# Moving the window loads of the first tiles to ScalarE's DMA queue, and low weights from PSUM copies

## What was changed

SP no longer loads the windows of tiles 0 and 1. ScalarE issues those of tile 0 before its first item, once the second pair load of tile 0 has landed, and those of tile 1 after its rounding at place 3 of round 0, once the stores of tile 1 are done. ScalarE copies `stage_back` and the rounded weights `w_hi` into PSUM banks, and VectorE's fold and its subtraction (in five pieces instead of one) read those copies. TensorE warms up before the low weights are ready and waits for them after.

```diff
+SECOND_LOADS_AT = (0, 3)
...
+        w_copies = [y[0], y[1], y[2], h[1], h[2]]
+
+        def pieces(weights, n):
+
+            many = len(SPLITS) // len(w_copies)
+            return weights[:, many * n:many * n + many, :, :].rearrange("p k c n -> p (k c n)")
...
             store_x(0)
             load_pairs(0)
-            load_windows(0, 0)
-            load_windows(0, 1)
-            store_x(1)
-            load_windows(0, 2)
-            load_pairs(1)
-            load_windows(0, 3)
-            store_x(2)
-            load_pairs(2)
-            for k in range(LOADS):
-                load_windows(1, k)
+            for t in (1, 2):
+                store_x(t)
+                load_pairs(t)
...
             act.wait_ge(s_weights, 16 * 6)
+            act.activation(z_psum[:, 0, :], stage_back.rearrange("p k n -> p (k n)"), ACT.Copy).then_inc(s_w_back, 1)
             act.activation(w_hi[:, :, :, :], stage[:, :, :, :], ACT.Copy).then_inc(s_w_hi, 1)
...
             load_others(act, 0, 0)
+            act.wait_ge(s_w_hi, 2)
+            for n, copy in enumerate(w_copies):
+                act.activation(copy[:, :], pieces(w_hi[:, :, :, :], n).bitcast(F32), ACT.Copy).then_inc(s_w_copy, 1)
+            act.wait_ge(s_xs[0][1], 16)
+            for k in range(LOADS):
+                load_windows(act, 0, k)
             for r, place in PLACES:
                 item = item_at(r, place)
                 if item and is_split(item[0], item[2]):
                     round_z(*item)
+                if (r, place) == SECOND_LOADS_AT:
+                    act.wait_ge(s_xx, 128)
+                    for k in range(LOADS):
+                        load_windows(act, 1, k)
...
-            dve.tensor_tensor(folded, folded, stage_back, ALU.add).then_inc(s_w_ready, 1)
+            dve.wait_ge(s_w_back, 1)
+            dve.tensor_tensor(folded, folded, z_psum[:, 0, :].rearrange("p (k n) -> p k n", n=P),
+                              ALU.add).then_inc(s_w_ready, 1)
             dve.wait_ge(s_w_hi, 2)
-            dve.tensor_tensor(w_lo[:, :, :, :], stage[:, :, :, :], w_hi[:, :, :, :].bitcast(F32),
-                              ALU.subtract).then_inc(s_w_ready, 1)
...
+            for n, copy in enumerate(w_copies):
+                dve.wait_ge(s_w_copy, n + 1)
+                dve.tensor_tensor(pieces(w_lo[:, :, :, :], n), pieces(stage, n), copy[:, :],
+                                  ALU.subtract).then_inc(s_w_lo, 1)
+            dve.wait_ge(s_w_lo, len(w_copies))
...
-            pe.wait_ge(s_w_ready, 4)
+            pe.wait_ge(s_w_ready, 3)
             pe.wait_ge(s_dense_weights, 16 * 7)
             pe.wait_ge(s_xx, 64)
             warm_up(WARM_PRODUCTS)
+            pe.wait_ge(s_w_lo, len(w_copies))
```

More of the change, by code:

```diff
@@ L234, in cin_tower @@
         s_w_hi = sem("s_w_hi")
+        s_w_back = sem("s_w_back")
+        s_w_copy = sem("s_w_copy")
+        s_w_lo = sem("s_w_lo")
         s_w_ready = sem("s_w_ready")
@@ L310, in load_others, with load_windows @@
                             ).then_inc(s_xs[t % 2][g], 16)
+        def load_windows(queue, t, k):
+            if t >= 2:
+                queue.wait_ge(s_z, POS[2, t - 2, LC // GC * (k + 1) - 1] + 1)
+            queue.dma_start(xb[:, t % 2, LC * k:LC * k + LC, :].rearrange("p c n -> p (c n)"),
+                            rows_of(t, LC * k, (N, P), (1, LC * N))).then_inc(s_xb[t % 2][k], 16)
         @block.sync
@@ L329, in load_pairs @@
                 load_copies(sp, t, 1)
[L331 to L335, removed]
             sp.dma_start(ids[:, :], t_["ids"]).then_inc(s_ids, 16)
@@ L367, in _ @@
                     for k in range(LOADS):
-                        load_windows(r + 1, k)
+                        load_windows(sp, r + 1, k)
                 if r + 3 < TILES:
@@ L543, in _ @@
             folded = w_whole[:, 0:L0_GROUPS, :, :].rearrange("p g c n -> p (g c) n")
-            dve.tensor_tensor(folded, folded, stage_back, ALU.add).then_inc(s_w_ready, 1)
+            dve.wait_ge(s_w_back, 1)
+            dve.tensor_tensor(folded, folded, z_psum[:, 0, :].rearrange("p (k n) -> p k n", n=P),
+                              ALU.add).then_inc(s_w_ready, 1)
             dve.wait_ge(s_w_hi, 2)
-            dve.tensor_tensor(w_lo[:, :, :, :], stage[:, :, :, :], w_hi[:, :, :, :].bitcast(F32),
-                              ALU.subtract).then_inc(s_w_ready, 1)
             dve.tensor_scalar(stage_rest[:, 1, :], w_rest[:, :].bitcast(F32), bias[:, 3:4], None,
                               ALU.mult).then_inc(s_w_ready, 1)
-            dve.wait_ge(s_w_ready, 3)
+            dve.wait_ge(s_w_ready, 2)
             dve.scalar_tensor_tensor(w_rest[:, :], stage_rest[:, 0, :], bias[:, 4:5], stage_rest[:, 1, :],
                                      ALU.mult, ALU.add).then_inc(s_w_ready, 1)
-            dve.wait_ge(s_w_ready, 4)
+            for n, copy in enumerate(w_copies):
[3 more added lines that the diff above has]
+            dve.wait_ge(s_w_lo, len(w_copies))
             behind = None
```

## What the kernel has to compute

```python
e = jnp.stack([tbl_0[ids[:, 0]], ..., tbl_31[ids[:, 31]]], axis=1)      # 512 x 32 x 16
# per layer i:
z = (x0[:, :, None, :] * h[:, None, :, :]).reshape(B, F * G, E)
y = jax.nn.relu(jnp.einsum('oc,bce->boe', Ws[i], z) + bs[i][None, :, None])
# layers 0 and 1: x_keep, h = first and second half of y; layer 2: x_keep = y
# the sums over E of all x_keep, joined to dense_ctx, then
h = jnp.maximum(h @ W_top1 + b_top1, 0.0)
h = jnp.maximum(h @ W_top2 + b_top2, 0.0)
y = h @ W_top3
```

## Baseline

| what | value |
|---|---|
| median of 3 runs | 516.07 us (514.75 to 516.25) |
| the profiled execution | 514.85 us, span 513.0 us |
| TensorE (PE) busy | 481.8 us, 94% |
| VectorE (DVE) busy | 434.8 us, 85% |
| GpSimd (POOL) busy | 397.6 us, 77% |
| ScalarE (ACT) busy | 259.6 us, 51% |
| DMA | 102.86 MB, mean 200 GB/s |
| chain that ended last | PE 86%, POOL 5%, DMA 4% |

### Profiler output for the unedited kernel

One profiled execution on the slowest core, in us unless ns is written; L12 is line 12 of the kernel. 1 busy time (PEld: TensorE's weight loads), 2 busy tenths in 40 slices (PEclk: granted clock), 3 DMA queues, 4 the chain that ended last, 5 costly groups with the idle time before them and its releaser, 6 DMA issues.

```text
span 513.0 us, 5149 instructions
## 1 busy us (share of the span) xinstructions
PE 481.8 (94%) x1678; PEld 304.6 (59%) x1678; DVE 434.8 (85%) x412; ACT 259.6 (51%) x316; POOL 397.6 (77%) x241
## 2 busy tenths in 40 slices
PE   0488899999999999999999999999999999999996
PEld 0244465656666676665666676566666666566664
DVE  0478898989898998989898998979898997987881
ACT  1142646555546548455555556455555546555441
POOL 5777498989989798979989896979989563737550
PEclk9998999999999999999999999999999999999998
DMA  8688977756656566656676565656656653440000
GB/s 277 203 280 295 386 266 227 263 216 213 235 177 256 194 195 222 249 192 224 232 232 217 169 236 191 234 193 208 234 176 259 199 187 152 146 182 0 1 1 0
DMA packets 35758, 102.86 MB, mean 200 GB/s; under 512 B 6002, under 2 KB 18546, under 8 KB 27411
## 3 DMA queue, kind: packets, MB, share of 16 engines
q1 hardware_dynamic: 31138, 100.78, 54.8%
q0 software_dynamic: 4096, 1.06, 2.4%
q10 hardware_dynamic: 496, 0.69, 0.4%
HBM read 97.26 MB, written 5.24 MB: 200 GB/s over the span
## 4 chain that ended last, share of the span: by engine, by line
PE 86%; POOL 5%; DMA 4%; issue 2%; ACT 2%; SPq 1%; DVE 0%; DVEq 0%; ACTq 0%
PE y L593 39%; PE y L586 14%; PE y L587 14%; PE y L605 14%; POOL xg L380 5%; DMA xb<-xx 2%; DMA xg<-in_table,idx 1%; PE top L644 1%; PE top L622 1%; PE top L638 1%; DMA xx<-xg 1%; PE y L611 1%; PE top L619 1%; ACT zh L410 1%; ACT h L433 0%
## 5 line engine op out<-in xcount | busy, mean ns | idle before, releaser
L387 POOL TENSOR_TENSOR zl<-z,zh 128x1024 fp32r<-128x1024 f32 x108 | 257.7, 2395 | 70.5 <-ACT zh L410 69.4
L496 DVE TENSOR_TENSOR z<-xb,h 128x1024 f32<-128x1024 f32 x209 | 246.6, 1211 | 5.7 <-ACT h L433 3.2
L593 PE MATMUL y<-z,w_whole 128*128 128x512 f32 x512 | 239.4, 595 | 3.0 <-DVE z L496 2.2
L410 ACT ACTIVATE zh<-z 128x1024 fp32r<-128x1024 f32 x113 | 119.6, 1058 | 140.1 <-DVE z L496 131.9
L380 POOL DMA_INDIRECT xg<-in_table,idx x128 | 139.3, 1088 | 28.3 <-issue 26.4
L593 PEld LDWEIGHTS y<-z,w_whole 128*128 128x128 f32 x512 | 96.5, 190 | 82.7 <-issue 71.7
L586 PE MATMUL y<-zh,w_hi 128*128 128x512 f32 x320 | 133.3, 417 | 4.3 <-ACT zh L410 4.3
L605 PE MATMUL y<-zl,w_hi 128*128 128x512 f32 x320 | 129.6, 495 | 0.0
L587 PE MATMUL y<-zh,w_lo 128*128 128x512 f32 x320 | 125.4, 392 | 0.0
L605 PEld LDWEIGHTS y<-zl,w_hi 128*128 128x128 f32 x320 | 60.6, 190 | 45.3 <-issue 37.9
L511 DVE TENSOR_TENSOR zl<-z_psum,zh 128x1024 fp32r<-128x1024 f32 x47 | 57.4, 1222 | 31.2 <-ACT zh L410 31.0
(11 more groups left out here) (48 smaller groups left out, 133.8 us busy)
## 6 DMA issues: line engine op xcount, KB each, us to landing
xb<-xx SPq DMA_DIRECT2D x64, 1024.0 KB, 5.2
xs<-xx SPq DMA_DIRECT2D x31, 512.0 KB, 5.2
xy<-xx SPq DMA_DIRECT2D x32, 256.0 KB, 4.6
xx<-xg SPq DMA_DIRECT2D x31, 128.0 KB
xg<-in_table,idx POOLq DMA_INDIRECT x128, 3.8
z<-in_w_split SPq DMA_DIRECT2D x1, 1280.0 KB, 6.4
wt<-in_wt SPq DMA_DIRECT2D x2, 512.0 KB, 8.8
xx<-xg SPq DMA_DIRECT2D x31, 32.0 KB
```

Source lines behind the costliest of these rows:

```text
L387: pool.tensor_tensor(zl_of(layer, t, g), z_of(layer, t, g), zh_of(layer, t, g).bitcast(F32), ALU.subtract).then_inc(s_zl_pool, 1)
L410: act.activation(zh_of(layer, t, g), z_of(layer, t, g), ACT.Copy).then_inc(s_zh, 1)
L496: dve.tensor_tensor(z_of(layer, t, g), many, one.unsqueeze(1).broadcast_to([P, GC, N]), ALU.mult).then_inc(s_z, 1)
L593: step = pe.matmul(acc, w_whole[:, n, j, :], zs[:, j, :], start=opens and j == 0, stop=ends and j == GC - 1)
```

## On the chip

The edit cost 2.0% of the run time.

The kernel after the change takes 525.01 us (524.14 to 526.69, 6 runs), against 515.41 us (512.65 to 516.88, 6 runs) for the kernel before: a ratio of 1.0203, 95% interval 1.0179 to 1.0226. The two medians by themselves are 9.6 us apart, a ratio of 1.019, which lies inside that interval. The kernel is slower; whether by more than 2% stays open. The profiled execution took 525.05 us, with a span of 523.2 us.

What follows compares the result with a forecast made beforehand. TensorE was taken to bound the body, gapless from 200 us and nearly so from 60, so only the start could save: 2.0 + 2.2 - 0.1 + 0.3 = 4.4 us off, giving 511.7 us (508.8 to 515.0).

Steps and rivals of the forecast that it cites:

- Nearly all of the 2.20 us saved: VectorE's wait for tile 1's pairs: a shorter gather issue and stores no longer behind windows save nearly all of 2.20 us.
- 1.97 us saved: VectorE's wait for tile 1's windows: issued about 10 us earlier, in SBUF by 50 us, so 1.97 us saved.
- The gathers: GpSimd's chain: a PSUM operand takes 1.97 us out of one 2.91 us gather issue, helping tile 1's pairs.
- The low weights' later end: Low-weight subtraction on VectorE, after five ScalarE copies, ends near 24.0 us where the first product began at 23.86: 0.1 us lost.
- 0.3 us won: Tile 0's pairs, without windows beside them, land up to 1 us sooner; ScalarE's issues may hold roundings: net 0.3 us won.
- The rival: Tile 0's 4 MB on ScalarE's queue delay tile 1's pairs 3 to 4 us: 518 us; chance of slower 0.06.

## Review

### Why the prediction was wrong

The forecast was 511.7 us (508.8 to 515.0); 525.01 us was measured. What failed is that the moved loads were given no price: the stores and pairs issued beside them were timed as if they ran alone.

**The main cause.** Eight loads of 1 MB were moved ahead of, or beside, smaller transfers that the next step needs, and all share 16 DMA engines that are then busy throughout. 4 MB take about 10 us, an estimate from the 407 GB/s that the trace shows at 30 to 37 us. Tile 1's stores, 320 KB, issued 1 us behind tile 0's windows, took 13.0 us instead of 3.7. Then tile 1's pairs and tile 1's windows started together, at 40.42 and 40.43 us, and the pairs took 11.6 us instead of 5.7. VectorE stood still for 13.23 us and everything behind it moved. With all windows put back on SP in the old order, and the PSUM copies kept, the kernel took 513.44 us; that is 11.6 us less, so the moved loads make the whole loss.

**"Nearly all of the 2.20 us saved" on VectorE's wait for tile 1's pairs: this step failed.** The wait grew to 13.23 us. The step counted that the stores start earlier, and they did (27.38 instead of 31.12), and not what was in flight when they did. The order of before looks like needless waiting but is a schedule: it put two window loads of tile 0 out, let the gathers and stores pass, and slid one more load behind the stores and one behind the pairs. With only tile 0's windows on ScalarE's queue the kernel took 518.46 us, and VectorE waited 6.69 us for the pairs.

**"1.97 us saved" on tile 1's windows: the wait went, the price was not seen.** Tile 1's windows were ready when VectorE asked, in the kernel after. But ScalarE's issue waits for the same stores as SP's pairs, so a late store makes both start at once. The prediction took it that the stores were in DRAM by 38 us; they were there at 40.4. Even when they are early the move does not pay: with only tile 1's windows on ScalarE they ran beside tile 2's stores, which took 17.8 us instead of 4.8, VectorE waited 7.59 us for tile 2's pairs, and the kernel took 521.91 us. The prediction had not looked at tile 2 at all.

**The gathers: the gain came, the mechanism stays open.** One gather issue took 2.91 us beside the low-weight subtraction, and the prediction hoped that an operand in PSUM would bring it to the usual 0.94. It did fall to 0.94, and so do the gather issues that now run beside the subtraction (21.65 and 22.90 us). But the subtraction was also moved 6 us later and cut into five pieces of about 0.6 us, and no run parts this from the place of the operand. With only the PSUM part of the change kept, SP's stores of tile 1 went 2.2 us earlier (28.88), of which 0.8 us reached VectorE, and the time fell from 514.74 to 513.44 us (ratio 0.9978, 0.9959 to 0.9998).

**The low weights' later end: right in kind.** VectorE's first product of tile 0's pairs began at 24.22 instead of 23.86 us, 0.4 us late where 0.1 was forecast.

**"0.3 us won" on tile 0's pairs: not so.** The second half of tile 0's pairs was waited for until 26.41 us, where it was used at 25.27 before, and VectorE's first product with windows came at 31.71 instead of 31.28. A loss of that size is within what traces of one execution differ by: in the five traces with no windows beside it this half landed between about 25.6 and 26.6 us, in the three with windows between 25.3 and 26.3. They show no gain.

**The rival.** The prediction's way to a slower kernel named the first collision (4 MB on ScalarE's queue beside the stores and pairs of tile 1), with the pairs 3 to 4 us later, 518 us and a chance of 0.06 for any slower kernel. With tile 0's windows alone on ScalarE's queue VectorE got the pairs 4.6 us later (45.09 instead of 40.52) and the kernel took 518.46 us. This case should have had the larger chance: the trace of before shows transfers at 350 to 400 GB/s while windows run, and 4 MB at that rate is an estimated 10 to 12 us that no other transfer can have whole. The second collision, of windows with pairs and with tile 2's stores, was in none of its cases.

**Is it the second queue?** Not for tile 0's windows. With tile 1's windows left for later and those of tile 0 issued by SP at the same time and in the same order, the stores landed at 39.67 us against 39.64 us with two queues, and the time was 518.24 against 518.46 us. The Trainium skill, in "DMA: Bandwidth & Descriptors", section "Queues, rings and completion order", says that SP and ScalarE each own one ring on each of the same 16 DMA engines, and not engines of their own. These two runs agree: another queue brought the stores no sooner.

**What stays open** is the exact turn between two queues. From 34 to 37 us ScalarE's and SP's queues moved about equal numbers of packets, 157 and 159 with rows of 8 KB, 474 and 451 with rows of 2 KB; but from 30 to 34 us it was 217 to 120 and 617 to 220. The same section of the Trainium skill says that an engine takes turns between queues by packets of typically 9 to 17 descriptors. A packet of the trace is about one row (7.4 KB each with rows of 8 KB), so these counts don't show where a turn ends. The size of the windows' rows seems to play a part: when they were made 2 KB by taking every other chunk, the stores took 10.7 us instead of 13.0.

**The clock** is a consequence. TensorE was granted 0.69 from 40 to 52 us and 0.62 from 52 to 60, a mix of its levels of 2.4 and 1.2 GHz, after it had run out of work at about 40 us. Its first four products then took 3.75 us, where four take 1.88 at full clock. VectorE did not wait for them: its next stop, 1.40 us before 55.74, was for the second half of the pairs. From 60 to 500 us the clock is full in both kernels.

### What to carry to other kernels

Before a big load is moved earlier, list what is in flight at its new time and which small transfer someone waits for next: at the 407 GB/s of this trace each MB ahead costs about 2.5 us, an estimate. An idle issuing queue is not an idle DMA engine, and here a free queue on another engine gave no priority. Two transfers released by one semaphore start together, so let the one that is needed later wait for the landing of the first (advice that no run here tried by itself).

### What was not expected of the hardware

- A store of 128 KB or less, issued from a second queue 1 us after 4 MB of loads, ended about 1 us after the loads did (13.0 us for tile 1's four stores), although SP's queue got as many packets through as the other from 34 to 37 us. The packets of the stores are small, but up to 38 us about one packet of the windows or more went for each of them (532 to 335 from 26 us on), and 379 of SP's 714 went in the last 2 us.
- A load written as four 2 KB rows per partition, which are neighbours on both sides, ran as packets of nearly 8 KB (157 packets for 1.16 MB). With a gap between the rows they were 2 KB (474 packets for 0.94 MB).
